# Distance transposes moved ahead, the joined row read by TensorE, the last top-k passes reordered and the last norm cut into five groups

## The chip, the cores and the metric

One core of a Trainium2 chip runs the whole program. The metric is the device time of one execution in microseconds (us). Before the change it is 742.16 us (median of 3 runs, 742.09 to 743.59).

## The reference

The reference is a chain of six layers on an input x of 2 sequences by 1024 positions by 256 features, each followed by a layer norm of x plus the layer's output:

```python
x = _layernorm(x + _L0_attn_ref(x, Wqkv, Wout))            # segment attention, 16 heads
x = _layernorm(x + _L0_xattn_ref(x, ctx_1024))             # softmax attention over the context
x = _layernorm(x + _L0_ffn_ref(x, W_r, W_k, W_v, ...))     # gated feed-forward
x = _layernorm(x + _L1_attn_ref(x, gate_W, value_W, ...))  # nine shifted copies of v, sigmoid gates, a norm
x = _layernorm(x + _L1_xattn_ref(ctx_1024, x))             # time warping, below
x = _layernorm(x + _L1_ffn_ref(x, patterns, ...))          # three top-k stages, below
```

Two layers matter here. The time warping (`_align_one`) takes the Euclidean distances D between the context rows (154 per sequence) and the 1024 positions, runs the recursion `R[i,j] = D[i,j] + min(R[i-1,j], R[i,j-1], R[i-1,j-1])`, walks back along the cheapest path, and adds the context rows met on the path to each position. The last layer averages gelu(x @ patterns) over the positions, keeps the top 256 of 2048, multiplies by a 1024 by 2048 matrix, keeps the top 128 of 1024, takes a softmax-weighted sum of values, multiplies by a third matrix, keeps the top 256 of 2048 and adds one row of 256 features to every position of the sequence.

## The kernel before

Everything stays in SBUF; the 2048 rows of x are 16 tiles of 128 rows (`X`), and their transpose is in `XT[0]` and `XT[1]`. Each engine has its own hand-written program, and the engines are tied by counting semaphores. An engine runs its program strictly in order. PSUM has eight banks: `TP[0]`, `TP[1]` for transposes and `M[0]` to `M[5]`.

**The stage of distances.** The fourth layer works on four groups `g` of 512 positions. TensorE makes the gate products, ScalarE the sigmoids (`gs`), VectorE the products and sums (`pr`, `acc`); `turn_mixed(g)` turns the sum back on TensorE, and `mixed_norm(g, step)`, six steps on VectorE with two short waits for GpSimd, leaves the normed rows in `X`. For the distances a group needs three things: its four tiles turned again ("x" in the list `DIST`: two transposes a tile on TensorE, a copy by ScalarE, `x_copy`), the squares of the turned tiles (ScalarE), and for each of two arms (the context read forwards, `r` = 0, and backwards, `r` = 1) a product of 77 rows by 512 positions, with the squares summed by a product with `nhalves` ("d"). ScalarE applies a relu and a square root and leaves the distances in `Drow`. SyncE's queue then stores each of the eight pieces to DRAM (`wave_d`) in a skewed layout and loads it back into `Dw`, 4 arms by 4 quarters of the sweep.

**The sweep.** VectorE makes 108 steps; in each step, 16 lanes of every arm advance one row of one 64-column chunk (a minimum, a scan, and a shuffle between lanes). Beside it TensorE and ScalarE turn the results of 8 (at the end 4) steps at a time into two flags per cell (`CHUNKS`), and SyncE stores the flags to `wave_r` at the ends named in `FLUSH`. The two arms meet in one row of the table: the function `joined` copied it to `J` by two small DMAs per lane, 32 in all, on SyncE's queue between the flag stores. After the sweep the last flags are stored, then the flags of every third row are loaded as `RR` (`rr_ld`), and VectorE finds the crossing in `J` (`jsum`, `jtop`, `jat`), makes the jump table `Zi` from `RR` in three scans, and four engines walk back, one arm each.

**The last layer.** Sequence 1 follows sequence 0 through three top-k searches (stages IN, PROC, OUT). Each search is eight passes; a pass is a `count` on VectorE, a small product (`hop`) on TensorE and a `climb` on VectorE; `ties` and `pick_out` end it. Between them TensorE has other work in a fixed order: `chosen` (8 products of one column), `out_product` (8 products of 256 columns per sequence, then a gelu on ScalarE), `make_row`, `process_row`, `output` (one product of 256 columns for each of 16 blocks `q`), and `stay_warm`, products whose result nobody reads. `process(1, ...)` is five multiply-and-sum instructions of 2048 elements on VectorE. `SHARE` blocks of the last output are made by VectorE (`output_share`). Then the last norm: four groups of four tiles, moments on VectorE, the power on GpSimd, the scaling on ScalarE, and one store per group.

Of the kernel before, what the change touches and what calls it, by code (L numbers as in the profile page):

```python
# [23 lines left out]
P = 128  # L24
# [6 lines left out]
def decoder(nc, x, x_t, ctx_in, ctx_back, ctx_t, w_qkv_t, w_out_t, w_r_t, w_k_t, w_v_t, mu_r, mu_k, gate_w_t, value_w_t, gamma, beta,  # L31
# [27 lines left out]
    with ExitStack() as top:  # L59
# [5 lines left out]
        def sem(name):  # L65
# [86 lines left out]
        J = sb(b_mem, "J", [B, 2, L + 1])  # L152
# [20 lines left out]
        beyond_pw = sb(p_mem, "beyond_pw", [P, 4 * L])  # L173
# [68 lines left out]
        ZB, KB = M[5], M[0]  # L242

# [21 lines left out]
        big_ok = sem("big_ok")  # L265
        sq_sum = sem("sq_sum")
        sq_sb, ah_sb, d_mm, d_sq, d_rt, dw_fill, big_st, wr_pad = (
            sem(n) for n in ("sq_sb", "ah_sb", "d_mm", "d_sq", "d_rt", "dw_fill", "big_st", "wr_pad"))
# [6 lines left out]
        FLUSH = (0, 32, 64, 96, T)  # L275
        assert T == CHUNKS[-1][1] + 4
        rw_st = sem("rw_st")
        ALL_ROWS = 16 * ARMS * (len(FLUSH) - 1)
        rr_ld = [sem(f"rr_ld{k}") for k in range(3)]
        pad_ok, io_f, p_ok, jn_ld, jn_ok, z_ok = (sem(n) for n in ("pad_ok", "io_f", "p_ok", "jn_ld", "jn_ok", "z_ok"))  # L280
        chased = [sem(f"chased{a}") for a in range(ARMS)]
        row_cp, en_mm, zc_ok, z_mm = sem("row_cp"), sem("en_mm"), sem("zc_ok"), sem("z_mm")
# [9 lines left out]
        out_st, x_end = sem("out_st"), sem("x_end")  # L292
# [17 lines left out]
        DIST = (("x", 0), ("x", 1), ("d", 0), ("x", 2), ("d", 1), ("x", 3), ("d", 2), ("d", 3))  # L310
# [8 lines left out]
        SHARE = 5  # L319
# [70 lines left out]

        @block.sync
        def _(sp):
# [22 lines left out]
            sp.wait_ge(big_ok, 1)  # L415
# [3 lines left out]
            sp.wait_ge(consts, 2)  # L419
            for a in range(1, ARMS, 2):  # L420
                sp.dma_start(wave_r[a, LEAD:LEAD + 1, 0:W], ones[0:1, 0:W]).then_inc(wr_pad, 16)
# [3 lines left out]
            def lanes_of(a, l0, n):  # L425
                return bass.AP(tensor=wave_d.tensor, offset=wave_d.offset + ((a * C + l0) * T + LEAD - SKEW * l0) * W,
                               ap=[[W, HF], [(T - SKEW) * W, n], [1, W]])

            sp.wait_ge(big_st, 16)
            for g in range(NG):  # L430
                b, h = g // 2, g % 2
                for r in range(2):
                    a, l0 = 2 * b + r, C // 2 * (1 - h if r == 0 else h)
                    sp.wait_ge(d_rt, 2 * g + r + 1)
                    sp.dma_start(lanes_of(a, l0, C // 2), Drow[:, a, l0:l0 + C // 2, :]).then_inc(dw_st[a], 16)
            for c in range(4):
                sp.wait_ge(dw_fill, c + 1)
                for a in range(ARMS):
                    sp.wait_ge(dw_st[a], 32)
                    sp.dma_start(Dw[32 * a:32 * a + C, 1 + TC * c:1 + TC * (c + 1), :].rearrange("p t w -> p (t w)"),  # L440
                                 wave_d[a * C:(a + 1) * C, TC * c:TC * (c + 1), :].rearrange("p t w -> p (t w)")).then_inc(dw_ld[c], 16)
# [3 lines left out]
            def joined(p):  # L445
                t, c0 = HF - 1 + LEAD - SKEW * p, 1 + W * (C - 1 - p)
                sp.wait_ge(w_row, t + 1)
                for r in range(2):
                    sp.dma_start(J[:, r, c0:c0 + W], Rw[32 * r + p:32 * r + p + 65:64, t + 1, 1:W + 1]).then_inc(jn_ld, 16)

            for n in range(len(FLUSH) - 2):
                t0, t1 = FLUSH[n], FLUSH[n + 1]
                if t1 == 96:
                    for p in range(C - 1, 3, -1):
                        joined(p)
                sp.wait_ge(fl_sb, 3 * sum(c1 <= t1 for _, c1 in CHUNKS))
                for a in range(ARMS):
                    sp.dma_start(swept(a, t0, t1), flag_words(t0, t1)[32 * a:32 * a + C]).then_inc(rw_st, 16)
            for p in range(3, -1, -1):
                joined(p)  # L460
            sp.wait_ge(fl_sb, 3 * len(CHUNKS))
            sp.wait_ge(fl_end, 2)
            for a in range(2):
                sp.dma_start(swept(a, FLUSH[-2], T), flag_words(FLUSH[-2], T)[32 * a:32 * a + C]).then_inc(rw_st, 16)
            sp.wait_ge(wr_pad, 16 * B)
            sp.wait_ge(pad_ok, 1)
            sp.wait_ge(rw_st, ALL_ROWS)
            for k in range(3):
                for a in range(2):
                    sp.dma_start(RR[32 * a:32 * a + RC, k, :], every_third(wave_r, a, k)).then_inc(rr_ld[k], 16)  # L470
            sp.wait_ge(jn_ld, 32 * C)
# [12 lines left out]
            for g in range(NG):  # L484
                sp.wait_ge(xo[6], min(4 * g + 4, NT - 2))
                if g == NG - 1:
                    sp.wait_ge(x_end, 2)
                sp.dma_start(ot[:, 4 * g:4 * g + 4, :], X[:, 4 * g:4 * g + 4, :]).then_inc(out_st, 16)
            sp.wait_ge(out_st, 16 * NG)
# [26 lines left out]
        def _(pool):  # L516
# [19 lines left out]
            nc.gpsimd.memset(bigt[:, :], BIG).then_inc(big_ok, 1)  # L536
# [16 lines left out]
            nc.gpsimd.memset(J[:, :, 0:1], BIG).then_inc(pad_ok, 1)  # L553
# [31 lines left out]
            def inv_std_shift(g):  # L585

                c = slice(4 * g, 4 * g + 4)
                pool.wait_ge(vr[6], g + 1)
                nc.gpsimd.tensor_tensor(rstd[:, c], ve[:, c], nhalf[:, :], ALU.pow).then_inc(sd[6], 1)
                nc.gpsimd.tensor_scalar(nmean[:, c], mv[:, c, 0], -1.0, None, ALU.mult).then_inc(sd[6], 1)  # L590
                pool.wait_ge(sd[6], 3 * g + 2)
                nc.gpsimd.tensor_tensor(shift[:, c], nmean[:, c], rstd[:, c], ALU.mult).then_inc(sd[6], 1)
# [7 lines left out]
            for g in range(2):  # L600
                inv_std_shift(g)
            row_added(1, range(NT - 3, NT))
            for g in range(2, NG):
                inv_std_shift(g)
# [3 lines left out]
        def _(act):  # L608
# [85 lines left out]
            for what, g in DIST:  # L694
                if what == "x":
                    for t in range(4 * g, 4 * g + 4):
                        x_copy(TP_X4, 0, t)
                    act.wait_ge(tp_out, TP_X4 + 4 * g + 4)
                    for k in range(2):
                        nc.scalar.activation(XT[1][:, k, G * g:G * g + G], XT[0][:, k, G * g:G * g + G], ACT.Square).then_inc(sq_sb, 1)  # L700
                else:
                    b, h = g // 2, g % 2
                    for r in range(2):
                        u, a = 2 * g + r, 2 * b + r
                        act.wait_ge(d_mm, u + 1)
                        nc.scalar.activation(M[u % 4][0:HF, :], M[u % 4][0:HF, :], ACT.Relu, scale=-1.0, bias=aah[0:HF, a:a + 1]).then_inc(d_sq, 1)
                        act.wait_ge(d_sq, u + 1)
                        half = Drow[:, a, 0, 0:1]
# [16 lines left out]
            for a in range(2, ARMS):  # L725
                act.dma_start(swept(a, FLUSH[-2], T), flag_words(FLUSH[-2], T)[32 * a:32 * a + C]).then_inc(rw_st, 16)
# [1322 lines left out]
```

## Time and profile before

| | |
|---|---|
| median of 3 runs | 742.16 us |
| profiled execution, its own time | 744.22 us |
| its span, first to last instruction | 742.5 us |
| TensorE busy | 612.5 us (82%) |
| VectorE busy | 496.4 us (67%) |
| ScalarE busy | 247.9 us (33%) |
| GpSimd busy | 75.1 us (10%) |
| chain that ended last | TensorE 51%, VectorE 33%, "issue" 8%, ScalarE 3%, DMA 3% |
| mean granted TensorE clock | 0.921 |

The span is the stretch that the trace covers; the profiled execution's own time is 1.72 us longer than its span, and 2.06 us above the median of the other runs. Busy shares are means over stages with different limits, so they do not say what a change in one stage is worth.

### The profile page before, as it was taken

What the parts mean: (1) busy time and instruction counts of PE and PEld (TensorE: products, weight loads), DVE (VectorE), ACT (ScalarE), POOL (GpSimd) and SP (SyncE); (2) the same over time, 40 slices, a digit from 0 to 9 for tenths busy, and PEclk for the clock granted to TensorE, in tenths of its full rate; (3) what the DMA queues carried; (4) which work ended last, traced back from release to release, by engine and by line L of the source; (5) the groups of instructions that cost most, each with busy time, mean ns of one, the idle gap of its engine ahead of it and who ended that gap; (6) DMA issues with size and microseconds to landing.
All of it is one profiled execution on the core that took longest, in us unless ns stands there. A gap on an engine that the chain in (4) does not pass through costs nothing.

```text
span 742.5 us, 8056 instructions
## 1 busy us (share of the span) xinstructions
PE 612.5 (82%) x2172; PEld 332.1 (45%) x2173; DVE 496.4 (67%) x1664; ACT 247.9 (33%) x604; POOL 75.1 (10%) x129
## 2 busy tenths in 40 slices
PE   7986889799899999996955676047999999999982
PEld 3432768576444434443322223045555445454661
DVE  2986767948637898898308998773814136567766
ACT  1665053431433332233542334011233434431104
POOL 2000111101100000001630000030101000000025
PEclk9999899899999999998997999556999999989896
DMA  9900000000000000000138221720002904500003
GB/s 300 311 1 0 1 1 1 0 1 0 1 0 2 0 0 1 0 1 0 25 74 178 29 29 26 198 85 2 0 0 107 400 4 165 232 0 1 1 0 113
DMA packets 31756, 42.57 MB, mean 57 GB/s; under 512 B 13940, under 2 KB 27560, under 8 KB 29408
## 3 DMA queue, kind: packets, MB, share of 16 engines
q1 hardware_dynamic: 31062, 41.32, 18.2%
q10 hardware_dynamic: 650, 0.74, 0.4%
q8 instruction: 18, 0.29, 0.2%
q14 instruction: 26, 0.21, 0.1%
HBM read 35.14 MB, written 6.90 MB: 57 GB/s over the span
## 4 chain that ended last, share of the span: by engine, by line
PE 51%; DVE 33%; issue 8%; ACT 3%; DMA 3%; SPq 1%; POOL 0%; ACTq 0%; DVEq 0%; POOLq 0%
PE PS L815 18%; PE PS L1217 8%; PE PS L1214 7%; DVE Rw L1575 4%; DVE stat L1311 4%; DVE acc L1548 3%; PE PS L1028 2%; PE PS L1019 2%; DVE Rw L1571 2%; DVE X L1340 2%; DVE pr L1544 2%; DVE cmax L1392 1%; PE PS L1023 1%; PE PS L844 1%; PE PS L1181 1%
## 5 line engine op out<-in xcount | busy, mean ns | idle before, releaser
L815 PE MATMUL PS<-XT,gateT 128*128 128x512 f32 x288 | 124.3, 592 | 0.8 <-ACT Vh L687 0.8
L815 PEld LDWEIGHTS PS<-XT,gateT 128*128 128x128 f32 x288 | 54.4, 190 | 68.5 <-issue 68.5
L692 ACT ACTIVATE gs<-PS 128x512 f32<-128x512 f32 x72 | 43.1, 599 | 87.9 <-PE PS L815 84.5
L541 POOL TENSOR_TENSOR rstd<-ve,nhalf 128x4 f32<-128x4 f32 x24 | 29.0, 1208 | 390.0 <-DVE ve L1316 390.0
L1217 PE MATMUL PS<-XT 128*128 128x512 f32 x128 | 66.7, 603 | 0.0
L1214 PE MATMUL PS<-XT 128*128 128x512 f32 x128 | 65.5, 593 | 0.6 <-ACT XT L614 0.6
L774 ACT ACTIVATE PS<-PS 128x512 f32<-128x512 f32 x64 | 37.2, 582 | 75.5 <-PE PS L1217 75.5
L1544 DVE TENSOR_TENSOR pr<-gs,Vh 128x512 f32<-128x512 f32 x64 | 43.7, 686 | 16.9 <-ACT gs L692 16.9
L614 ACT COPY XT<-PS 128x256 f32<-128x256 f32 x80 | 27.1, 371 | 64.5 <-PE PS L808 64.4
L1028 PE MATMUL PS<-iotaf,ones 1*128 x52 | 15.0, 355 | 35.9 <-DVE Zi L1645 26.5
L1067 PE MATMUL PS<-Rw,identx 128*128 128x512 f32 (+1 forms) x28 | 15.5, 638 | 27.8 <-DVE Rw L1575 27.8
L1548 DVE TENSOR_TENSOR acc<-acc,pr 128x512 f32<-128x512 f32 x56 | 38.3, 684 | 0.0
L1575 DVE TENSOR_TENSOR_SCAN Rw<-Dw,Rw 128x64 f32<-128x64 f32 x107 | 37.6, 352 | 0.2
L1569 DVE TENSOR_TENSOR Dw<-Rw 128x64 f32<-128x64 f32 x108 | 24.3, 225 | 18.4 <-DMA Dw<-wave_d 14.5
L1217 PEld LDWEIGHTS PS<-XT 128*128 128x128 f32 x128 | 22.9, 190 | 26.8 <-issue 26.8
L807 PE MATMUL PS<-identx,X 128*128 128x128 f32 x80 | 23.9, 307 | 11.1 <-ACT XT L614 8.3
L1214 PEld LDWEIGHTS PS<-XT 128*128 128x128 f32 x128 | 23.2, 190 | 21.1 <-issue 20.7
L1833 DVE SCALAR_TENSOR_TENSOR cdump<-pwt_sb,krow 128x2048 bf16<-128x2048 f32 x13 | 29.0, 2289 | 3.6 <-ACT krow L742 3.6
L1311 DVE BATCH_NORM_STATS2 stat<-res 128x6 f32<-128x256 f32 x88 | 30.9, 413 | 0.6
L1340 DVE TENSOR_SCALAR X<-res,mv,rstd 128x256 f32<-128x256 f32 x80 | 27.9, 411 | 3.6 <-POOL rstd L541 3.4
L1028 PEld LDWEIGHTS PS<-iotaf,ones 1*128 1x128 f32 x52 | 12.9, 306 | 38.3 <-issue 38.3
L815 PE MATMUL PS<-XT,wsT 128*128 128x512 f32 x64 | 28.5, 595 | 0.9 <-ACT XT L614 0.9
(306 smaller groups left out, 1092.0 us busy)
## 6 DMA issues: line engine op xcount, KB each, us to landing
pwt_sb<-fn_process_input_weights SPq DMA_DIRECT2D x13, 1024.0 KB, 7.3
procT<-_process_input_weights_t SPq DMA_DIRECT2D x1, 3072.0 KB, 23.8
gateT<-in_L_attn_gate_W_t SPq DMA_DIRECT2D x1, 2304.0 KB, 11.4
XT<-in_x_t SPq DMA_DIRECT2D x4, 512.0 KB, 7.7
X<-in_x SPq DMA_DIRECT2D x1, 2048.0 KB, 14.3
XT<-n_L_ffn_input_patterns_t SPq DMA_DIRECT2D x1, 2048.0 KB, 14.3
op<-in_L_ffn_output_patterns SPq DMA_DIRECT2D x1, 2048.0 KB, 14.4
out<-X SPq DMA_DIRECT2D x4, 512.0 KB, 3.0
```

The source lines that it names most:

```text
L541: nc.gpsimd.tensor_tensor(rstd[:, 4 * g:4 * g + 4], ve[:, 4 * g:4 * g + 4], nhalf[:, :], ALU.pow).then_inc(made, 1)
L692: nc.scalar.activation(gs[:, u % 4, :], M[u % 4], ACT.Sigmoid).then_inc(g_sig, 1)
L774: nc.scalar.activation(M[u % 2], M[u % 2], ACT.Gelu, accum_out=acts[:, b, q, h:h + 1]).then_inc(a_gelu, 1)
L815: last = nc.tensor.matmul(dst, a, b_, start=i == 0, stop=i == len(parts) - 1)
L1028: last = nc.tensor.matmul(KB[:, r:r + 1], ones[0:1, :], iotaf[:, bass.ds(z, 1)], start=True, stop=True)
L1214: nc.tensor.matmul(M[u % 2], ipT[:, 0, P * q:P * q + P], XT[1][:, 0, span], start=True, stop=False)
L1217: nc.tensor.matmul(M[u % 2], ipT[:, 1, P * q:P * q + P], XT[1][:, 1, span], start=False, stop=True).then_inc(a_mm, 1)
L1311: tick(V.bn_stats(stat[:, j, :], src(j)))
L1340: V.tensor_scalar(X[:, t, :], res[:, g % 2, j, :], mv[:, t, 0:1], rstd[:, t:t + 1], ALU.subtract, ALU.mult).then_inc(xo[n], 1)
L1544: V.tensor_tensor(dst, gs[:, u % 4, :], Vh[:, c, b, v0:v0 + G], ALU.mult).then_inc(g_mul, 1)
L1548: tick(V.tensor_tensor(acc[:, g % 2, c, :], acc[:, g % 2, c, :], pr[:, (u - 1) % 4, :], ALU.add))
L1575: V.tensor_tensor_scan(Rw[:, t + 1, 1:W + 1], Dw[:, t, :], Dw[:, t + 1, :], Rw[:, t + 1, 0:1] if t else 0.0, ALU.min, ALU.add).then_inc(w_ ...
```

## The change

1. The order on TensorE and ScalarE around the distances: the single list `DIST` becomes `DIST_PE` and `DIST_ACT`. The tiles of the three finished groups are turned before `turn_mixed(3)`; the distances of groups 0 to 2 follow while VectorE norms group 3. The sum over the two halves of the squares is made by VectorE for every group (`square_sum`), between the steps of `mixed_norm(3, ...)`, so each unit "d" has one `nhalves` product.
2. The last distance piece is stored by ScalarE's queue, and the `Dw` loads of arms 2 and 3 go there too (`wave_load`), as do the loads and stores that `last_rows` groups.
3. The joined row: per lane and arm side, one product of two identity columns with 64 columns of `Rw` on TensorE, into PSUM (`JOINED`); ScalarE copies one side to `J`, VectorE reads the other in PSUM. The 32 small DMAs are gone.
4. `FLUSH` has one more end; after the sweep only steps 100 to 107 are stored, and the first columns of `RR` are loaded before that store has landed.
5. The order of TensorE's and VectorE's work in the last top-k passes, with four more `stay_warm` products and one fewer; `SHARE` goes from 5 to 3; the last norm runs in groups of 4, 4, 4, 2 and 2 tiles, of which VectorE scales the last two.

```diff
-        FLUSH = (0, 32, 64, 96, T)
+        FLUSH = (0, 32, 64, 88, 100, T)
+        EARLY = 100
+        SOON = W * ((EARLY - SLOTS) // SKEW + 1)
...
-        DIST = (("x", 0), ("x", 1), ("d", 0), ("x", 2), ("d", 1), ("x", 3), ("d", 2), ("d", 3))
+        DIST_PE = [("x", 0), ("x", 1), ("x", 2), ("mixed", 3)] + [("d", u) for u in range(5)] + [("x", 3)] + [("d", u) for u in range(5, 8)]
+        DIST_ACT = ([("x", 0), ("x", 1), ("x", 2), ("square", 0), ("square", 1), ("d", 0), ("square", 2)] + [("d", u) for u in range(1, 4)]
+                    + [("x", 3), ("square", 3)] + [("d", u) for u in range(4, 8)])
...
-        SHARE = 5
+        SHARE = 3
+        ENDS = ((0, 4), (4, 8), (8, 12), (12, 14), (14, 16))
+        BY_ACT = 3
...
+        def lane_store(eng, u):
+            g, r = u // 2, u % 2
+            b, h = g // 2, g % 2
+            a, l0 = 2 * b + r, C // 2 * (1 - h if r == 0 else h)
+            eng.wait_ge(big_st, 48)
+            eng.dma_start(lanes_of(a, l0, C // 2), Drow[:, a, l0:l0 + C // 2, :]).then_inc(dw_st[a], 16)
+
+        def wave_load(eng, c, arms):
+            eng.wait_ge(dw_fill, c + 1)
+            for a in arms:
+                eng.wait_ge(dw_st[a], 32)
+                eng.dma_start(Dw[32 * a:32 * a + C, 1 + TC * c:1 + TC * (c + 1), :].rearrange("p t w -> p (t w)"),
+                              wave_d[a * C:(a + 1) * C, TC * c:TC * (c + 1), :].rearrange("p t w -> p (t w)")).then_inc(dw_ld[c], 16)
+
+        def last_rows(eng, arms):
+
+            eng.wait_ge(fl_sb, 3 * len(CHUNKS))
+            eng.wait_ge(fl_end, 2)
+            for a in arms:
+                eng.dma_start(swept(a, EARLY, T), flag_words(EARLY, T)[32 * a:32 * a + C]).then_inc(rw_end, 16)
+            eng.wait_ge(pad_ok, 1)
+            eng.wait_ge(big_st, 48)
+            eng.wait_ge(rw_st, MOST_ROWS)
+            for a in arms:
+                eng.dma_start(RR[32 * a:32 * a + RC, 0, 0:SOON], every_third(wave_r, a, 0)[:, 0:SOON]).then_inc(rr_ld[0], 16)
+            eng.wait_ge(rw_end, 16 * ARMS)
+            for a in arms:
+                eng.dma_start(RR[32 * a:32 * a + RC, 0, SOON:], every_third(wave_r, a, 0)[:, SOON:]).then_inc(rr_ld[0], 16)
...
+            for u in range(2 * NG - 1):
+                sp.wait_ge(d_rt, u + 1)
+                lane_store(sp, u)
             for c in range(4):
-                sp.wait_ge(dw_fill, c + 1)
...
+                wave_load(sp, c, range(2))
             sp.wait_ge(d_mm, 2 * NG)
             sp.dma_start(ipT[:, :, :], halved(in_pat_t)).then_inc(ld_ip, 16)
...
-                for r in range(2):
-                    sp.dma_start(J[:, r, c0:c0 + W], Rw[32 * r + p:32 * r + p + 65:64, t + 1, 1:W + 1]).then_inc(jn_ld, 16)
...
+            act.wait_ge(d_rt, 2 * NG)
+            lane_store(act, 2 * NG - 1)
+            for c in range(4):
+                wave_load(act, c, range(2, ARMS))
+            def joined_out(n):
+                act.wait_ge(jn_mm, C * (n + 1))
+                nc.scalar.copy(J[:, 1 + 512 * n:513 + 512 * n], JOINED[0][:, 512 * n:512 * n + 512]).then_inc(jn_sb, 1)
...
             for c, (t0, t1) in enumerate(CHUNKS):
+                if c == len(CHUNKS) - 1:
+                    joined_out(0)
...
+            joined_out(1)
+            last_rows(act, range(2, ARMS))
...
+            def joined(p):
+
+                t, c0 = HF - 1 + LEAD - SKEW * p, W * (C - 1 - p)
+                pe.wait_ge(w_row, t + 1)
+                for r in range(2):
+                    nc.tensor.matmul(JOINED[r][:, c0:c0 + W], ident[:, 32 * r + p:32 * r + p + 65:64], Rw[:, t + 1, 1:W + 1],
+                                     start=True, stop=True).then_inc(jn_mm, 1)
...
-            stay_warm(1, M[3])
+            stay_warm(2, M[3])
             hop(1, IN, 1)
             chosen(0, 0, 2)
             hop(1, IN, 2)
-            chosen(0, 2, 5)
+            chosen(0, 2, 4)
+            stay_warm(1, M[3])
             hop(1, IN, 3)
-            chosen(0, 5, NP_)
-            hop(1, IN, 4)
+            chosen(0, 4, NP_)
             stay_warm(1, M[3])
...
+            for n in range(4, PASSES):
+                hop(1, IN, n)
+                out_product(0, 2 * n - 8, 2 * n - 6)
             ties_hop(1, IN)
-            out_product(0, 6, 8)
             make_row(1, ROW_BANKS[1][0:1])
+            hop(0, OUT, 0)
             out_columns(0)
-            hop(0, OUT, 0)
             make_row(1, ROW_BANKS[1][1:2])
             hop(0, OUT, 1)
             make_row(1, ROW_BANKS[1][2:])
+            hop(0, OUT, 2)
             pe.wait_ge(a_gelu, 4 * NQ)
-            process_row(0, 6)
-            hop(0, OUT, 2)
-            process_row(6, NQ)
+            process_row(0, NQ)
             stay_warm(1, M[1])
             process_columns()
             stay_warm(2, M[0])
-            most(1)
             turn_keys(1, PROC)
             hop(1, PROC, 0)
+            most(1)
             stay_warm(1, M[0])
             hop(1, PROC, 1)
+            stay_warm(1, M[0])
...
-            for g in range(NG // 2, NG):
+            def square_sum(g):
                 dve.wait_ge(sq_sb, 2 * g + 2)
                 both = XT[1][:, :, G * g:G * g + G]
                 V.tensor_tensor(both[:, 0, :], both[:, 0, :], both[:, 1, :], ALU.add).then_inc(sq_sum, 1)
 
+            square_sum(0)
+            for step in range(6):
+                mixed_norm(NG - 1, step)
+                if step == 1:
+                    square_sum(1)
+                elif step == 4:
+                    square_sum(2)
+            square_sum(3)
```

## Rows read from the trace of the kernel before

**Rows 1.** Busy time by stage: stretch, its length, then each engine, clock, DMA share.

```profile
520.00:640.00 120.00, 118.40 (x354) 60.06 (x353) 55.61 (x175) 44.24 (x130) 6.06 (x18) 1.00 0.34 133
```

**Rows 2.** The chain that ended last, around the start of the sweep: start, length, what.

```profile
384.73 2.59 DMA wave_d<-Drow
...
387.34 3.60 DMA Dw<-wave_d
```

**Rows 3.** Timeline 344 to 359 us: start, length, engine, line, [idle before, releaser].

```profile
344.12 0.69 DVE L1544 TENSOR_TENSOR pr<-gs,Vh 128x512 f32<-128x512 f32 x1
...
348.26 1.43 DVE L1311 BATCH_NORM_STATS2 stat<-PS 128x6 f32<-128x256 f32 x4 [2.06 <-PE PS L990]
...
348.74 0.74 ACT L614 COPY XT<-PS 128x256 f32<-128x256 f32 x2 [6.93 <-PE PS L808]
...
349.95 0.80 ACT L614 COPY XT<-PS 128x256 f32<-128x256 f32 x2 [0.47 <-PE PS L808]
...
358.28 1.38 DVE L1340 TENSOR_SCALAR X<-res,mv,rstd 128x256 f32<-128x256 f32 x4 [1.12 <-POOL rstd L541]
```

**Rows 4.** Timeline of TensorE, one unit of the distances of the later groups.

```profile
378.07 1.88 PE L1019 MATMUL PS<-XT,ctxT 128*77 128x512 f32 x4
379.79 1.02 PE L1023 MATMUL PS<-XT,nhalves 128*77 128x512 f32 x2
```

**Rows 5.** Stretches of 1 us: PE, PEld, DVE, ACT, POOL busy, clock, DMA share.

```profile
346.00:347.00 1.00, 0.75 (x4) 0.75 (x5) 0.20 (x1) 0.00 (x0) 0.00 (x0) 0.50 0.00 0
...
356.00:357.00 1.00, 1.00 (x4) 0.33 (x3) 0.93 (x7) 0.00 (x0) 0.00 (x0) 1.00 0.00 0
```

**Rows 6.** DMA issues of the whole trace: count, size of one, us to landing.

```profile
XT<-n_L_ffn_input_patterns_t SPq DMA_DIRECT2D x1, 2048.0 KB, 14.3
...
out<-X SPq DMA_DIRECT2D x4, 512.0 KB, 3.0
```

**Rows 7.** The chain after the sweep.

```profile
462.60 0.49 SPq L449
...
467.94 2.14 DMA wave_r<-tail
...
470.85 3.20 DMA RR<-wave_r
```

**Rows 8.** Timeline 461 to 469 us of ScalarE, its queue, and VectorE.

```profile
461.03 0.41 ACT L722 ACTIVATE tail<-tail 128x256 f16<-128x256 f16 x1
462.04 1.87 ACTq L726 DMA_DIRECT2D wave_r<-tail  x2
...
468.57 1.21 DVE L1588 TENSOR_TENSOR jsum<-J 2x1024 f32<-2x1024 f32 x1 [6.61 <-DMA J<-Rw]
```

**Rows 9.** Timeline of TensorE in the last top-k searches.

```profile
664.08 0.20 PE L1117 MATMUL PS<-digit,cnt 128*128 128x17 bf16 x1 [0.33 <-DVE above L1777]
...
670.25 0.29 PE L1124 MATMUL PS<-level,later 128*128 128x16 f32 x2
...
712.60 0.18 PE L1117 MATMUL PS<-digit,cnt 128*128 128x17 bf16 x1
...
713.63 0.18 PE L1117 MATMUL PS<-digit,cnt 128*128 128x17 bf16 x1
```

**Rows 10.** Timeline of VectorE in the same stretch.

```profile
672.72 0.48 DVE L1777 TENSOR_SCALAR_CACHE_REDUCE above<-seekrow,floor 128x256 bf16<-128x256 f32 x1 [1.53 <-ACT seekrow L768]
...
679.48 0.18 DVE L1784 SCALAR_TENSOR_TENSOR reach<-PS,floor 128x17 f32<-128x17 f32 x1 [1.11 <-PE PS L1117]
```

**Rows 11.** Stretches of 5 us in the last layer.

```profile
665.00:670.00 5.00, 5.00 (x15) 3.62 (x15) 2.49 (x19) 0.00 (x0) 0.00 (x0) 0.54 0.00 0
...
690.00:695.00 5.00, 4.90 (x15) 2.90 (x16) 4.15 (x28) 3.13 (x4) 0.00 (x0) 0.51 0.00 0
```

**Rows 12.** The chain at the end of the program.

```profile
724.77 0.84 DVE oshare L1870
...
736.23 1.04 POOL rstd L589
```

More of the change, by code:

```diff
@@ L599, in _ @@
             row_added(0, range(TB))
[L600 to L603, printed above, removed]
+            inv_std_shift(0)
+            row_added(1, range(*ENDS[-1]))
+            for g in range(1, len(ENDS)):
                 inv_std_shift(g)
@@ L701, in _ @@
                 else:
+                    g, r = n // 2, n % 2
                     b, h = g // 2, g % 2
[L703 to L708, printed above, removed]
-                        first, step = ((C - 1 - C // 2 * h) * W, [[-W, C // 2], [1, W]]) if r == 0 else (C // 2 * h * W + W - 1, [[W, C // 2], [-1, W]])
-                        nc.scalar.activation(bass.AP(tensor=half.tensor, offset=half.offset + first, ap=[half.ap[0]] + step),
-                                             M[u % 4][0:HF, :].rearrange("p (c w) -> p c w", w=W), ACT.Sqrt, scale=2.0).then_inc(d_rt, 1)
+                    a = 2 * b + r
@@ L1072, in _ @@
                 nc.tensor.matmul(left[:, 0:n], nident[:, :], Dw[:, t0:t1, :], start=False, stop=True).then_inc(fl_mm, 1)
+                while lane >= 0 and HF + LEAD - SKEW * lane <= t1:
+                    joined(lane)
+                    lane -= 1
+            while lane >= 0:
+                joined(lane)
+                lane -= 1
             pe.wait_ge(fl_sb, 3 * len(CHUNKS))
@@ L1945, in _ @@
             count(0, OUT, 0)
-            out_values(0)
             out_low(0, 0)
             climb(0, OUT, 0)
+            out_values(0)
             count(0, OUT, 1)
             out_low(0, 1)
-            out_bits(0)
             climb(0, OUT, 1)
             count(0, OUT, 2)
-            process(1, range(1))
+            out_bits(0)
+            out_low(0, 2)
+            column_keys(0, OUT, zval[:, 0, :])
             climb(0, OUT, 2)
-            process(1, range(1, ON_DVE[1]))
+            process(1, range(ON_DVE[1]))
             proc_values(1)
@@ L1962, in _ @@
                     column_keys(1, PROC, pact[:, 1, :])
-                    out_low(0, 2)
-                    column_keys(0, OUT, zval[:, 0, :])
                 elif n == 1:
@@ L2005, in _ @@
             output_share()
-            for g in range(NG):
+            for g in range(len(ENDS)):
                 last_norm(g)
-            last_apply()
+            for g in range(BY_ACT, len(ENDS)):
+                last_apply(g)
         block_stack.close()
```

260 lines of the change are left out of this document (122 added, 138 removed).

## The prediction

> **What bounds the kernel now.** I first read the busy time by stage. From 520 to 640 us TensorE is busy 118.40 of 120 us at full clock [rows 1]; nothing of the change is in that stage, so it only moves. What the change touches lies in four places outside it, and there no engine is full: the time goes in hand-overs, which the chain of what ended last shows.
>
> Before the sweep, the last piece of distances is stored from 384.73 us, and the first quarter of `Dw` has landed at 390.94 [rows 2]. The pieces come late because TensorE and ScalarE stand idle while VectorE finishes group 3: ScalarE waits 6.93 us until 348.74 and copies its first turned tiles only then, although groups 0 to 2 were ready [rows 3].
>
> After the sweep, the chain runs through SyncE's queue, which still issues small copies of the joined row from 462.60 us; the last flag store starts at 467.94 and `RR` lands at 474.05 [rows 7].
>
> In the top-k searches TensorE and VectorE hand over to each other about once a microsecond [rows 9], and in part of it TensorE is granted only half its clock: 0.54 in 665 to 670 us and 0.51 in 690 to 695 [rows 11].
>
> At the end VectorE is on the chain with `output_share` and the moments, then GpSimd's power [rows 12], and the last store.
>
> **Part 1, distances.** ScalarE may start when the last gate product is done, at 344.12 + 0.69 = 344.8 us [rows 3]. Twelve tiles are six pairs; pairs start 1.2 us apart at half clock (348.74 to 349.95), the last takes 0.74 to 0.80 [rows 3]: all copied by 344.8 + 6.0 + 0.8 = 351.6. `turn_mixed(3)` now stands behind them. TensorE reaches it near 350.9, and it took about 2 us at half clock (VectorE waited 2.06 us for it [rows 3]): 352.9. VectorE has `square_sum(0)` first, which waits for two squares of ScalarE (about 0.6 each, scaled from 0.41 for 256 columns [rows 8]) and takes 0.69 [rows 3]: 353.5. The norm took 11.4 us (348.26 to 358.28 + 1.38 [rows 3]); `square_sum(1)` adds 0.7, `square_sum(2)` falls into the wait of 1.12 us before the last step [rows 3]. Group 3 is ready at 353.5 + 11.4 + 0.7 = 365.6, against 359.7 before. So the moved step makes group 3 6 us later. It is covered: TensorE has five units "d" to do meanwhile.
>
> A unit with one sum product takes 1.72 + 0.86 = 2.6 us at full clock (378.07 to 379.79, then to 380.81) [rows 4]. Eight are 20.6. The four units of groups 0 and 1 had a second sum product, so 4 times 0.86 = 3.4 us of work is gone too. The clock is 0.50 at 346 and 1.00 from 356 us [rows 5]; up to 356 I take half rate, which costs (356 − 352.9)/2 = 1.5 us. The four last tiles are two pairs with little to overlap, 2.0 us. Units end at 352.9 + 20.6 + 2.0 + 1.5 = 377.0; the tiles are wanted at 352.9 + 13 + 1.5 = 367.4, after 365.6. With relu and root (1.3 us from the unit's end in the old trace too, 383.4 to 384.73) the last piece is ready at 378.3: 6.4 us earlier. If the tiles were late by 3 us, or the clock came back early, this is 3.5 to 8.
>
> The store and first load took 384.73 to 390.94, 6.2 us [rows 2]. Now arms 2 and 3 go through ScalarE's queue, so the store no longer has them behind it, but SyncE has issued eight loads of arms 0 and 1 and then `ipT`, 2048 KB that take 14.3 us [rows 6], about when the last store begins. Before, `ipT` stood behind all `Dw` loads. Nothing in the trace shows two queues meeting here. Bounds: 1 us saved (fewer bytes are left to load), or `ipT` first (the rival below). Near the first end I take 0.7 us lost. Part 1: 6.4 − 0.7 = 5.7 saved, range 3 to 8.
>
> The Trainium skill, "DMA: Bandwidth & Descriptors", section "Issuing engines are not separate DMA queues", says that transfers started by different engines end on the same 16 engines and interleave. By that rule a second queue gives the last load no lane of its own; taken as fair halves it would make my 0.7 about 3.
>
> **Part 2, joined row and last flags.** The sweep itself gets no instruction and no wait. TensorE gets 32 products of 64 columns, two passes each. A pass is not in the trace: at least 64/512 of 0.43 us, 0.05 (a quarter of 1.72 is a pass of 512 columns [rows 4]), at most 0.15 (0.29 for two passes of the `later` product [rows 9]). I take 0.08, nearer the column count, hence 0.3 a lane. Six lanes stand ahead of the last flags where TensorE has no slack: 1.9 us. The last flags end at 461.44 now [rows 8], so 463.3. Four more lanes and ScalarE's copy: 464.3. ScalarE then issues two stores; before, two took 1.87 us [rows 8], for 12 steps each; for 8 steps I take 1.2: 465.5. Landing 2.14 and the rest of `RR` 3.20 [rows 7] with hand-overs: 471.0, against 474.07. VectorE no longer waits 6.61 us for `J` [rows 8]; its four steps of about 1.2 us end near 469.4, ahead of `RR`. Saved: 3.0. Bounds: passes of 0.15 and issues of 0.93 leave 0.7; passes of 0.05 and short issues give 4.3.
>
> **Part 3, searches.** From the hop of pass 4 to the ties 6.2 us go by (664.08 to 670.25), at half clock. At full clock a pass takes 1.03 us (712.60 to 713.63) [rows 9], and two output products of 256 columns (0.43 each, half of 0.86 [rows 4]) fit into it: 4.1 us, so 2.1 saved. Then `count(0, OUT, 0)` no longer waits 1.53 us for the gelu [rows 10], as all `out_product` are done before the ties. `hop(0, OUT, 2)` no longer stands behind six `process_row`: VectorE's wait of 1.11 us is gone [rows 10]. Against that, `out_bits`, `out_low(0, 2)` and `column_keys` come ahead of `process`, about 1.0 us. Sum 2.1 + 1.5 + 1.1 − 1.0 = 3.7. This needs the clock to stay up; three `stay_warm` products of 0.43 are new before pass 4, in gaps where TensorE waited. If it falls as now, eight products at 0.86 to 1.0 make four passes of 2.0, 8.2 us: 2.0 lost, and the rest saves 2.4: 0.4 in all. I take 3.7. After `process` one more `stay_warm` at half clock ([rows 11], 690 us) may delay a hop by up to 1 us: 0.5 lost. One `output` fewer before `out_product(1)`: 0.4 saved.
>
> **Part 4, last norm.** `SHARE` 3 frees VectorE of two steps of 0.84 [rows 12], and gives TensorE two products of 0.43, so the row of sequence 1 is 0.9 late (728.6). VectorE norms sequence 0 meanwhile. Its adds start near 729.0 instead of 729.9, and from there it has 8 tiles in three groups instead of two: a fixed part of about 0.7 more, cancelled by GpSimd's shorter turn (only the power, 1.04 [rows 12], ahead of the last scaling). I take 0.9 for the earlier start, and 0.7 for a last store of 256 KB instead of 512 KB, which lands in 3.0 [rows 6]. Saved 1.6, range 0.5 to 2.5.
>
> **Sum.** 5.7 + 3.0 + 3.7 − 0.5 + 0.4 + 1.6 = 13.9 us. The profiled execution has 744.22 us (span 742.5 and 1.7 outside it), which becomes 730.3; the median of the runs is 2.06 lower, so 742.16 − 13.9 = 728.3.
>
> **The rivals.**
> - *The clock falls in the searches as before*: part 3 gives 0.4 instead of 3.7, time 731.6. For it: TensorE's work there stays thin. Against: the added products. 25%.
> - *Half clock longer in the distances.* Twelve tiles of transposes now come first, and in the old trace the clock rose to full only at 356, after the first "d" products began at 353. If it rises that much after the new ones begin, a little under 3 us, that is 356 again; if one more stretch like it passes, 359, and 1.5 us more: 729.8. 12%. The Trainium skill, "TensorE: Matmul & The Clock Gate", section "Part 4: PE-mode transpose", says that transposes do not count as busy for the clock. By that rule the tiles in front do nothing for it.
> - *`ipT` ahead of the last load*: issued near 379, 14.3 us [rows 6], landed at 393.3, the sweep at 394 instead of 385. Time 728.3 + 9 = 737.3; half of it, 732.8. Against: `Dw` is on the other queue. 10%, most of it below 735.
> - *Slower than before*: the thin stretch 345 to 353 leaves TensorE at half clock through the units. Each unit costs 2.6 more; it decides above 13.9/2.6 = 5.4 units beyond the first. With all eight, 19 us more: 747. Against: the old trace regained full clock within 3 us of such units. 3%.
>
> **How the numbers follow.** The forecast has 43% (its own range 726 to 731), the three milder rivals 47%, slower 3%; 5% for savings beyond the bounds' middle (under 723), 2% for no change. The range for 8 in 10 is 722.5 to 734.5. No change means within 0.2%, 1.5 us, about what a measurement can tell. Faster 0.95, same 0.02, slower 0.03.
>
> **What would show it.** The last store of `Drow` about 6.4 us earlier, counted from the last gate product; the sweep's first step 5.7 earlier; the sweep still 70 us; last flags about 2 us later after the sweep's end, `RR` about 3 earlier; no wait for `J`; full clock between 662 and 670 on the old scale; `process(1)` without a gap; last norm ending 1.6 earlier relative to the last `kept`. The prediction is wrong if the tiles of group 3 come after TensorE has run out of units, if the first quarter of `Dw` takes far over 7 us, or if half clock remains in the searches.

## The result and the profile after

The changed kernel takes 733.85 us (median of 4 runs, 733.67 to 737.82), against 742.51 for the kernel before on the same chip: ratio 0.989 (95% interval 0.986 to 0.993), 8.7 us less. The forecast was 728.3, 13.9 us less. The profiled execution takes 733.97 us, its span is 732.3 (742.5 before), the mean granted clock 0.925 (0.921). Of all executions in this document one was in a slower state (775.85 us at a mean clock of 0.826, in experiment 3), and its ratio leaves it out.

The span is cut at marks which both traces have. Left: us from the mark before. Right: what the change saved in that stretch.

| up to | before | after | saved | forecast |
|---|---|---|---|---|
| last gate product on VectorE (`pr`) starts (nothing changed ahead of it) | 344.12 | 343.03 | 1.1 | 0 |
| last piece ready, its store starts | 40.6 | 33.05 | 7.6 | 6.4 |
| first scan of the sweep | 6.56 | 13.90 | −7.3 | −0.7 |
| jump table done | 95.55 | 90.74 | 4.8 | 3.0 |
| searches of sequence 1 start | 172.54 | 172.47 | 0.1 | 0 |
| values of `process(1)` done | 29.40 | 26.56 | 2.8 | 3.7 |
| ties of stage OUT, sequence 0 | 11.57 | 9.94 | 1.6 | −0.5 |
| last `kept` done | 21.87 | 22.71 | −0.8 | 0.4 |
| end | 20.28 | 19.90 | 0.4 | 1.6 |

Behind the last gate product 9.1 us are saved. The spans differ by 10.2 us, more than the medians, because the traced execution of the kernel before lies 1.7 us above its median.

One line holds most of the miss: the two DMAs ahead of the sweep. The chain of the kernel after, against [rows 2] (start, length, what):

```profile
376.08 7.05 DMA wave_d<-Drow
...
383.15 6.48 DMA Dw<-wave_d
...
389.98 0.30 DVE Rw L1625
```

The same store took 2.59 us before [rows 2], and the load 3.60. The timeline of the two issuing queues (start, length, queue, line) shows what else was under way:

```profile
373.87 3.65 SPq L412 DMA_DIRECT2D Dw<-wave_d  x8
376.08 0.63 ACTq L406 DMA_DIRECT2D wave_d<-Drow  x1
376.81 9.47 ACTq L412 DMA_DIRECT2D Dw<-wave_d  x8
377.57 0.41 SPq L472 DMA_DIRECT2D XT<-n_L_ffn_input_patterns_t  x1
```

SyncE had started all eight loads of arms 0 and 1 by 377.5 us, and `ipT` at 377.6, before the last store had ended. Busy time by stretch (stretch, length, engines, clock, DMA share, GB/s), while the last store runs, after and then before:

```profile
376.00:383.10 7.10, 0.00 (x0) 0.00 (x0) 0.00 (x0) 0.05 (x1) 6.49 (x5) 0.59 1.12 148
```

```profile
384.70:387.30 2.60, 0.00 (x0) 0.00 (x0) 0.00 (x0) 0.00 (x1) 0.00 (x0) 0.81 0.74 159
```

The engines move about 150 GB/s in both, at a DMA share of 0.74 before and 1.12 after. The store's 154 KB in 7.05 us are 22 GB/s, so after the change most of it belongs to others. From issue to landing, against [rows 6]:

```profile
XT<-n_L_ffn_input_patterns_t SPq DMA_DIRECT2D x1, 2048.0 KB, 16.4
Dw<-wave_d SPq DMA_DIRECT2D x8, 108.0 KB, 5.2
Dw<-wave_d ACTq DMA_DIRECT2D x8, 108.0 KB, 9.7
```

The distances themselves went nearly as forecast. Timeline, against [rows 3] (`L1020` is `turn_mixed(3)`, `L1600` is `square_sum(0)`, `L1048` the first unit "d", `365.81` the last four tiles):

```profile
343.74 0.65 ACT L626 COPY XT<-PS 128x256 f32<-128x256 f32 x2 [3.02 <-DVE pr L1587]
...
349.99 1.92 PE L1020 MATMUL PS<-identx,acc 128*128 128x128 f32 x8
...
351.68 0.69 DVE L1600 TENSOR_TENSOR XT<-XT 128x512 f32<-128x512 f32 x1 [6.58 <-ACT XT L713]
351.69 1.84 PE L1048 MATMUL PS<-XT,ctxT 128*77 128x512 f32 x2
...
365.81 0.65 ACT L626 COPY XT<-PS 128x256 f32<-128x256 f32 x2 [1.51 <-PE PS L838]
```

After the sweep, against [rows 7, 8], timeline of the joined row:

```profile
455.77 1.06 PE L1091 MATMUL PS<-Rw,identx 128*2 128x64 f32 x16
...
462.24 0.58 ACT L732 COPY J<-PS 2x512 f32<-2x512 f32 x1 [0.20 <-PE PS L1091]
462.30 0.84 ACTq L420 DMA_DIRECT2D wave_r<-tail  x2
463.04 1.21 DVE L1639 TENSOR_TENSOR jsum<-J 2x1024 f32<-2x1024 f32 x1 [2.41 <-ACT J L732]
...
467.99 0.66 DVE L1651 TENSOR_TENSOR code<-RR,iotam 128x1024 f16<-128x1024 f16 x1
```

A pass of 64 columns takes 0.066 us (1.06/16), a flag store issues in 0.42 (0.84/2). VectorE takes up `RR` (`L1651`) straight behind its own steps, without a wait: `RR` is no longer last, the joined row is.

In the searches the clock still falls. The first stretch at half clock begins where it began before, 3.9 us behind the start of the searches (3.4 before), but it lasts from 657.1 to 660.5 us, where it was 662.8 to 669.6. The second is from 694.7 to 698.0 us, much later than the one from 690.1 to 696.9 before: 41.5 us behind the start instead of 30.7. Stretches of TensorE at half clock, and timeline rows of two output products at half clock, then at full:

```profile
657.00:660.00 3.00, 3.00 (x11) 2.34 (x11) 1.75 (x9) 0.00 (x0) 0.00 (x0) 0.52 0.00 0
...
694.00:698.00 4.00, 4.00 (x16) 3.46 (x16) 0.23 (x1) 0.00 (x0) 0.00 (x0) 0.58 0.00 0
```

```profile
658.40 2.06 PE L1224 MATMUL PS<-owT,agg 128*128 128x256 f32 x4
...
661.39 1.11 PE L1224 MATMUL PS<-owT,agg 128*128 128x256 f32 x4
```

At the end, against [rows 12], the timeline and one stretch:

```profile
719.20 2.49 DVE L1938 TENSOR_TENSOR res<-orow,X 128x256 f32<-128x256 f32 x4 [0.26 <-ACT orow L809]
719.24 1.83 POOL L610 TENSOR_TENSOR res<-X,orow 128x256 f32<-128x256 f32 x2 [0.88 <-ACT orow L809]
...
727.42 1.95 SPq L500 DMA_DIRECT2D out<-X  x3
727.73 0.74 DVE L1948 TENSOR_SCALAR X<-res,mv,rstd 128x256 f32<-128x256 f32 x2 [0.27 <-POOL rstd L601]
```

```profile
728.50:730.00 1.50, 0.00 (x0) 0.00 (x0) 0.00 (x0) 0.00 (x0) 0.00 (x0) 0.50 1.03 342
```

VectorE's four adds take 2.49 us, beside GpSimd's two adds of the same kind in their first 1.83 us. In the kernel before, VectorE's four took 1.42 us and GpSimd's began behind them:

```profile
729.89 1.42 DVE L1885 TENSOR_TENSOR res<-orow,X 128x256 f32<-128x256 f32 x4
...
731.65 2.09 POOL L597 TENSOR_TENSOR res<-X,orow 128x256 f32<-128x256 f32 x3
```

Three of the five stores, 1024 KB, are issued from 727.42 on.

### The profile page after: what moved, and what is told of

Read it like the earlier page. It is cut to its first block, busy times and chain, and to the rows that moved or that the text cites. A ratio compares the mean times of both kernels' runs of the same rounds, so it can differ in the third digit from the quotient of the medians.

```text
span 732.3 us, 8185 instructions
## 1 busy us (share of the span) xinstructions
PE 614.3 (84%) x2240; PEld 335.2 (46%) x2241; DVE 496.0 (68%) x1668; ACT 248.4 (34%) x607; POOL 74.5 (10%) x124
## 4 chain that ended last, share of the span: by engine, by line
PE 54%; DVE 33%; issue 7%; DMA 3%; ACT 2%; POOL 0%; SPq 0%; POOLq 0%; DVEq 0%; ACTq 0%
PE PS L845 19%; PE PS L1260 8%; PE PS L1257 8%; DVE Rw L1625 4%; DVE acc L1591 3%; DVE stat L1351 3%; PE PS L1054 2%; PE PS L1048 2%; DVE Rw L1621 2%; DVE X L1383 2%; DVE pr L1587 2%; PE PS L1241 2%; DVE cmax L1435 1%; PE PS L1204 1%; PE PS L874 1%
## 6 DMA issues: line engine op xcount, KB each, us to landing
op<-in_L_ffn_output_patterns SPq DMA_DIRECT2D x1, 2048.0 KB, 13.9
```

## The experiments

Three sets of four kernels, each set on one chip beside the kernel before, whose medians were 744.4, 747.3 and 743.2 us; so kernels are compared by ratio, and stretches by trace. The intervals of the ratios are 4 to 9 us wide, so what is worth a few us is read from the traces, one for each kernel. "Base" is the third kernel of the first set, with both kinds of DMA held back.

**1. What stands before the last store.** Four kernels, each the changed one with only the queues edited. `ipT` held back until the first quarter of `Dw` is there:

```
             sp.wait_ge(d_mm, 2 * NG)
+            sp.wait_ge(dw_ld[0], 16 * ARMS)
             sp.dma_start(ipT[:, :, :], halved(in_pat_t)).then_inc(ld_ip, 16)
```

> The changed kernel, with one more wait: the load of ipT (2048 KB) is issued only when the first quarter of Dw has landed. The mark is the time from the last root (start of the last store to wave_d) to the sweep's first step: 6.3 us before the change, 13.6 after it. Theory A (ipT alone takes the 7.3 us): the mark falls to about 7 and the ratio to the kernel before to about 0.980. Theory B (the eight loads of arms 0 and 1 that SyncE issues ahead of the last store take it): the mark stays at 11 to 13, since ipT was issued 1.5 us after the store only; ratio 0.987. Both in part: 9 to 11.

Instead of `ipT`, the loads of quarters 1 to 3 held back, in SyncE's queue (shown) and in ScalarE's alike:

```
-            for c in range(4):
-                wave_load(sp, c, range(2))
+            wave_load(sp, 0, range(2))
             sp.wait_ge(d_mm, 2 * NG)
             sp.dma_start(ipT[:, :, :], halved(in_pat_t)).then_inc(ld_ip, 16)
+            sp.wait_ge(dw_ld[0], 16 * ARMS)
+            for c in range(1, 4):
+                wave_load(sp, c, range(2))
```

> The changed kernel, with the first quarter of Dw (108 KB for each arm) alone ahead, then ipT, and the other three quarters of all arms issued on both queues only when the first quarter has landed. Theory A (ipT): nothing is mended, the mark stays at 13 us, ratio 0.989 as after the change. Theory B (the loads ahead): the last store takes about 2.6 us again instead of 7.05; its load still meets ipT, so the mark is 7 to 10 us; ratio 0.981 to 0.985. Delayed later quarters must not be seen: the second is wanted 17.5 us after the sweep starts.

Both (the base):

> The changed kernel, with only the first quarter of Dw ahead; the later quarters and then ipT are issued when it has landed. Both theories say that the mark comes back to 6.3 us or a little less (the loads of arms 0 and 1 have landed by then, so only 216 KB are left instead of 432): 5.5 to 6.3, ratio 0.979 to 0.980, and a time of about 726 us. If it stays above 8, two queues at once are slow in themselves.

And everything on SyncE's queue in the old order, last store ahead of all loads, `ipT` last:

```
-            for u in range(2 * NG - 1):
+            for u in range(2 * NG):
...
-                wave_load(sp, c, range(2))
+                wave_load(sp, c, range(ARMS))
```

> The changed kernel, with all eight stores and all sixteen loads on SyncE's queue in the order of the kernel before (quarter by quarter, all four arms), ipT last; nothing is held back. Theory A and theory B: mark 6.3 us as before, ratio 0.980. If the mark stays far above, the loss has another cause than the order of the queues (GpSimd's memsets, which now run at the same time, or the DRAM side).

| | median, us | ratio, interval | store + load, us |
|---|---|---|---|
| `ipT` late | 730.03 | 0.981 (0.979 to 0.984) | 9.5 |
| loads late | 731.30 | 0.983 (0.981 to 0.986) | 10.1 |
| both late | 726.09 | 0.978 (0.972 to 0.984) | 5.0 |
| one queue | 728.41 | 0.980 (0.977 to 0.984) | 6.2 |

The chain's store and load, in this order of kernels:

```profile
373.49 6.53 DMA wave_d<-Drow
380.04 2.95 DMA Dw<-wave_d
```

```profile
376.50 7.63 DMA wave_d<-Drow
384.16 2.50 DMA Dw<-wave_d
```

```profile
376.55 2.59 DMA wave_d<-Drow
379.16 2.38 DMA Dw<-wave_d
```

```profile
375.05 2.60 DMA wave_d<-Drow
377.67 3.64 DMA Dw<-wave_d
```

With only the loads in front, the last store takes 6.5 us, nearly the 7.05 of the changed kernel. With the loads late it takes 7.6, where I expected 2.6: `ipT` is then issued 1.3 us ahead of the store (375.23 us), and in the changed kernel 1.5 us behind it. With neither in front it takes 2.6, as before. The load behind it takes 6.48 us only where both are under way (2.95 and 2.50 with one). Each edit alone wins 3.4 to 4.1 of the 13.5 us, both together 8.6. So in the changed kernel the loads delay mainly the store, and `ipT` mainly the load behind it.

The old order on one queue gives 2.6 us for the store too, with sixteen loads issued right behind it. GpSimd's work beside the store is not the cause: with both late it is busy for 2.53 of the 2.60 us. With both late, store and load are 1.2 us quicker than before the change (6.2 [rows 2]), which is the first bound of the forecast (1 us saved); up to the first scan it is 6.1 us in that trace, against 6.56.

**2. Is `RR` or the joined row last?** On the base, the early columns of `RR` are no longer loaded ahead of the last flags:

```
+            eng.wait_ge(rw_end, 16 * ARMS)
             for a in arms:
                 eng.dma_start(RR[32 * a:32 * a + RC, 0, 0:SOON], every_third(wave_r, a, 0)[:, 0:SOON]).then_inc(rr_ld[0], 16)
-            eng.wait_ge(rw_end, 16 * ARMS)
```

> The kernel with the loads of arms 0 and 1 and ipT both held back, and now the early columns of RR (those that do not need the last flags) are loaded only after the last flags have landed. Reading of the trace after: the joined row (ScalarE's copy of J, then VectorE's steps) ends last there, at 8.2 us after the sweep, so RR has slack and nothing changes: at most 1 us more, about 726. Rival, the forecast's own step: RR lands last, and the eight loads then behind each other cost 1 to 2 us more.

Ratio 0.978 (0.974 to 0.982), as the base. First scan to jump table 91.63 us against 90.92, 0.7 more. VectorE's wait for it (engine, line, releaser, us, times, longest):

```profile
DVE code L1655 <- DMA RR<-wave_r: 0.8, 1, 0.8
```

So in the changed kernel the joined row ends last, and `RR` has little slack: without its early load it comes last, by 0.8 us.

**3. More products to keep the clock up.** On the base:

```
             chosen(0, 0, 2)
+            stay_warm(1, M[3])
...
             hop(1, IN, 3)
+            stay_warm(1, M[3])
...
-            chosen(1, 0, NP_)
+            chosen(1, 0, NP_ // 2)
             output(0, 0, 1)
+            chosen(1, NP_ // 2, NP_)
+            stay_warm(1, M[3])
             out_product(1, 0, LANES)
```

> Same base (726.1). Two more stay_warm products among the passes of hop(1, IN) and one, with half of chosen(1), put where TensorE waits ahead of out_product(1). If TensorE falls to half clock at 656 and 695 us of the trace after because it is thin there, full clock stays through both stretches: about 2 us in the first and 1.5 us in the second, 722 to 723. Rival: the fall does not come from thin work and the products only stand in front of others: 0 to 0.5 us more.

Ratio 0.973 (0.967 to 0.978), not apart from the base's. From the start of sequence 1's searches to the last `kept` it takes 58.8 us against 57.9. The second fall comes all the same (between 686 and 690 us, in the base's trace too). The first fall is absent from the base's trace too, so that half tells nothing. The rival holds for the second fall: 0.9 us of added work (it said up to 0.5), no clock gained.

**4. Who adds the row in the last norm.** On the base, VectorE makes all eight adds:

```
-            OWN = range(TB, ENDS[-1][0])
+            OWN = range(TB, NT)
...
-            row_added(1, range(*ENDS[-1]))
```

> Same base. In the last norm VectorE does all eight adds of sequence 1 and GpSimd none. Theory: the four adds on VectorE took 2.49 us instead of 1.42 because GpSimd's two ran at the same time. Then four take 1.42 again and six about 2.2: the last norm ends 0.3 us earlier at most, 725.8, and the row of the adds shows 0.36 us each. Rival: they are slow because of their own operands; six then take 3.7 us and the end is 1.2 us later.

Ratio 0.975 (0.970 to 0.980). The adds, in the second trace of this kernel (set three):

```profile
716.64 1.44 DVE L1941 TENSOR_TENSOR res<-orow,X 128x256 f32<-128x256 f32 x4 [0.27 <-ACT orow L812]
```

0.36 us each again. Last `kept` to end 18.84 us against 19.89 in the base: 1.05 less, more than the 0.3 I expected. The last three stores are issued from 1.8 us ahead of the end of the last scaling on (723.80 against 725.64), where it was 1.05 ahead, and the last lands 3.1 us after it, not 3.8. The scaling itself ends 0.3 us earlier, as expected; the other 0.7 us come from the stores. Theory held, size missed.

**5. Part 3 alone undone.** On the base, TensorE's and VectorE's order in the searches as before the change:

```
-            for n in range(4, PASSES):
-                hop(1, IN, n)
-                out_product(0, 2 * n - 8, 2 * n - 6)
+            hop(1, IN, 4)
...
-            process(1, range(ON_DVE[1]))
+            process(1, range(1))
+            climb(0, OUT, 2)
+            process(1, range(1, ON_DVE[1]))
```

> Same base with the order of the searches as before the change, the last norm in the new groups. The traces give the new order 2.9 us up to the end of process(1), 1.6 more up to the ties, less 0.9 up to kept(1): 3.6 in all, and the forecast had 3.7 - 0.5 + 0.4 = 3.6. Expected: 3.6 us more than the base, 729.7. Rival: the gain is the clock's, which falls at other places from run to run, and the orders differ by under 1 us.

Ratio 0.980 (0.975 to 0.985). Start of sequence 1's searches to the last `kept`: 62.84 us, as in the kernel before (62.84), against 59.2 after and 57.9 in the base. Part 3 is worth 3.6 to 4.9 us, by how often the clock falls. The ratio, against the base's 0.978, would not show it.

**6. The changed kernel again.** No edit; the same text on a second chip.

> The changed kernel once more. In its first trace TensorE's granted clock fell to half at 657 and at 694 us; in the trace of the variant with late loads, which has the same instructions there, it fell at neither place. Theory: the places of the falls differ from execution to execution, so a second trace shows them elsewhere or not at all, and the searches take up to 3 us less or more; store and first load again take 13 to 14 us. Rival: the order of the instructions fixes them, and both falls come back at the same instructions.

734.92 us, ratio 0.987 (0.981 to 0.993). Store and first load: 13.4 us from the store's start to the first scan. My theory on the clock fell: both falls come back at the same instructions (stretch of the first below), and the stretch takes 59.22 us, as the first time (59.21).

```profile
659.00:662.00 3.00, 3.00 (x10) 2.04 (x10) 1.45 (x8) 0.00 (x0) 0.00 (x0) 0.50 0.00 0
```

Yet the order doesn't fix them alone. Twelve traces have the new order (experiment 3 with three products more): in eight the first fall comes, in four it does not; the second comes in eleven. The variant with late loads has neither, and takes 56.28 us. Two stretches of its trace, which lies 3 us earlier:

```profile
651.00:654.00 3.00, 2.75 (x22) 2.20 (x21) 2.31 (x17) 0.78 (x1) 0.00 (x0) 1.00 0.00 0
654.00:657.00 3.00, 3.00 (x16) 2.10 (x15) 2.48 (x13) 0.00 (x0) 0.00 (x0) 1.00 0.00 0
```

TensorE was as busy ahead of the place (2.75 of 3 us) as in the changed kernel (2.76 of 3 in 654 to 657). What decides between fall and no fall stays open; a fall costs 1.4 to 1.6 us.

**7. The best version beside it.** Both DMAs late and all adds on VectorE.

> Both loads held back, and VectorE does all eight adds of sequence 1 (the version timed best so far), beside the changed kernel on the same chip. Expected: 7 us less than the changed kernel (about 6.5 from store and load, 1 from the adds): ratio about 0.978 against 0.988. Rival: noise of that size between chips has made the versions look apart; they come out within 2 us of each other.

727.93 us, ratio 0.978 (0.973 to 0.983), 7.0 us less than the changed kernel on the same chip, as expected. The intervals of the two ratios still touch (up to 0.983, and from 0.981 on); the trace shows 5.4 us from the last store's start to the first scan instead of 13.4, and 18.9 us from the last `kept` to the end instead of 19.9.

**8. Part 4 alone undone.** On the base, `SHARE` 5, four groups, GpSimd negates the means and adds three rows:

```
-        SHARE = 3
-        ENDS = ((0, 4), (4, 8), (8, 12), (12, 14), (14, 16))
+        SHARE = 5
...
-            row_added(1, range(*ENDS[-1]))
+            row_added(1, range(NT - 3, NT))
```

> Both loads held back, and the last norm and its share of the products as before the change (SHARE 5, four groups, GpSimd negating the means and adding three rows). The forecast gave the new form 1.6 us; the trace after shows 0.4 from the last kept to the end. By the trace: 0.4 us more than with the new form, 20.3 us from kept to the end against 19.9. By the forecast: 21.5 us.

Ratio 0.980 (0.976 to 0.985). Last `kept` to end: 20.6 us, against 19.9 with the new form and 20.3 in the kernel before. The new form is worth 0.4 to 0.7, not 1.6.

**9. The second sum product.** On the base, one more product of sums in each of the four units of groups 0 and 1. It counts half of the squares twice, so these distances, and the result, are not those of the reference:

```
+                    if g < 2:
+                        nc.tensor.matmul(M[n % 4][0:HF, :], nhalves[:, 0:HF], XT[1][:, 1, G * g:G * g + G], start=False, stop=False)
```

> Both loads held back, and each of the four units of groups 0 and 1 gets a second sum product again (on data that makes the distances of these groups too small: the row of sums is counted once more in part). Theory of part 1: TensorE sets the pace of the units, so four products of 0.86 us make the last piece 3.4 us later, and about half of the 7.5 us gained there came from leaving them out. Rival: the units wait for the turned tiles of group 3 anyway and hide them: under 1 us later.

Ratio 0.981 (0.976 to 0.986). The chain, one unit (`L1056` is the added product):

```profile
354.61 1.72 PE PS L1052 x4
356.33 0.86 PE PS L1056 x2
357.19 0.86 PE PS L1057 x2
```

Last gate product to last store takes 34.3 us; 30.9 in experiment 6, where the clock came back at the same place (352 us in both, with the last gate product at 347.1). That is 3.4 us: TensorE sets the pace of the units, and the tiles of group 3 are in time.

## Why the forecast missed, step by step

**Part 1, pieces.** The mechanism was right. With the last gate products of the two traces laid on each other (1.1 us added to the trace after), the units began at 352.8 us (352.9 forecast), and group 3 was ready at 365.6, as forecast. The last piece was 7.6 us earlier (6.4), 3.4 of it from the sum products. Full clock was back at 354.4 instead of 356, worth 0.7, and the last four tiles kept TensorE for 1.5 us instead of 2.0.

**Part 1, "near the first end I take 0.7 us lost".** This is the step that failed: store and load cost 7.3 us more, so Part 1 brought 0.2 us instead of 5.7. The prediction named "the first quarter of `Dw` takes far over 7 us" as a sign of being wrong, and it came. No row stood behind the 0.7. I reasoned that the store no longer had two arms' loads behind it, and counted queues; by the four kernels of experiment 1, what counts is what has been handed to the 16 DMA engines when the store is issued. Before, one queue put the store ahead of every load. The change put half of the loads ahead of or beside it, and `ipT` ahead of the load that follows. The rival "`ipT` ahead of the last load" was the nearest: its times, 732.8 for half and 737.3, hold the 733.85 measured, and I gave it 10%. That it holds the number is in part luck: it looked at the load only, and at `ipT` only; experiment 1 shows that without `ipT` the loads still hold the store for 6.5 us.

The Trainium skill, "DMA: Bandwidth & Descriptors", section "Issuing engines are not separate DMA queues", says that transfers started by different engines interleave on the same engines. The trace agrees: 1.12 of DMA share and 7.05 us for a store of 2.59. Its fair halves, about 3 us by my reading, were the better price, and still under the 7.3 measured.

**Part 2.** 4.8 instead of 3.0. The last flags end 2.2 us after the sweep's last scan instead of 0.3, the 1.9 forecast, and VectorE's steps in the joined row end at 468.0, or 469.3 with the first scans laid on each other (469.4 forecast). The term that was off is `RR`, which I had at 471.0, behind them. ScalarE's copy of `J` does not delay the stores (SyncE's start at 462.06, ScalarE's at 462.30, beside the copy); I had put it and four lanes ahead of them, 1.0 us. Two issues take 0.84 instead of 1.2, and in experiment 2 the chain has 1.76 us for landing and 2.99 for `RR`, where I took 2.14 and 3.20. So `RR` is in time, and the joined row, forecast to end ahead of it, is last.

**Part 3.** 3.6 in all, and 3.7 − 0.5 + 0.4 = 3.6 forecast, but the parts differ: 2.8, +1.6, −0.8. The condition of the step, full clock, was not met, and half clock in the searches was named as a sign of being wrong. With the starts of the searches laid on each other (6.2 us added to the trace after), the first fall came at 663 us, as before, but full clock was back 3 us earlier, so 0.9 of the 3.7 was lost and not all. The half clock that stood at 690 to 697 us before did not come there, which gave 1.6 back. The fall at 694.7 cost 1.6 (57.9 us from the start of the searches to the last `kept` in the base with it, 56.3 in the trace without), and made a loss of 0.8 out of a gain of 0.8. The equal sum is luck to that extent. The rival for a clock that falls as before was priced wrongly: without the 2.1 and with 2.0 lost, its own terms leave 1.6 − 2.0 = −0.4 instead of 0.4, and 732.4 us instead of 731.6.

**Part 4.** 0.4 instead of 1.6. VectorE's adds began 6.8 us after the last `kept` instead of 7.7, the 0.9 forecast. Then two terms failed. GpSimd's two adds now stand beside VectorE's four, which take 1.07 us more (2.49 against 1.42 in the trace before, where GpSimd's began 1.8 us later); experiment 4 takes this back, and shows that it cost 0.3 us at the end of the last scaling. And a smaller last store did not land sooner: the end comes 3.8 us after the last scaling, and came 3.6 after it before. Three stores, 1024 KB at 342 GB/s, are 3 us of full DMA engines; before, two stores of 512 KB were the same 1024 KB.

The Trainium skill, "GPSIMD Engine Reference", section "1. Specifications", says that GpSimd shares its SBUF interfaces with VectorE and contends with VectorE's instructions that have two SBUF inputs. The adds are such instructions, and the traces agree: 0.62 us each on average beside GpSimd's adds, 0.36 without them.

**What is left over.** 5.5 us too few from Part 1 (6.6 from its DMAs, less 1.1 from its pieces), 1.2 from Part 4, and 1.8 more than forecast in Part 2: 4.9 us, the difference between 13.9 and the 9.1 that the traces show behind the last gate product, to a tenth.

## What to carry to other kernels

Before a transfer on the critical path is issued, list the transfers already handed to the DMA engines by every queue, not only by its own; moving a store to an idle queue buys nothing when others have filled the engines, and a wait in front of bulk loads can be worth more than a second queue. An edit that brings two engines to start the same kind of work at once should be priced with both running. And when a step is shortened, price the next one in line too: the joined row took the place of `RR`.

## What the runs showed of the hardware

**The clock can come back while TensorE only turns tiles.** In the kernel with `ipT` late, the granted clock fell at 343.9 us, at the end of the 3.7 us in which TensorE waited ahead of the turns, and was full again from 347, with nothing but `L838` and `L839`, products that turn tiles, in between; the first unit "d" began at 349.9. It did the same in experiments 6 and 9 (full from 352, the first unit at 354.5). In the best version's trace the same products ran at half clock from 349 to 355 and full clock came only at 358, in the first unit:

```profile
345.00:347.00 2.00, 1.87 (x8) 1.11 (x8) 0.00 (x0) 1.12 (x4) 0.00 (x0) 0.50 0.00 0
347.00:349.00 2.00, 1.72 (x10) 0.83 (x9) 0.00 (x0) 1.56 (x5) 0.00 (x0) 0.93 0.00 0
```

```profile
354.00:356.00 2.00, 1.87 (x10) 1.69 (x10) 0.00 (x0) 1.48 (x5) 0.00 (x0) 0.50 0.00 0
...
358.00:360.00 2.00, 2.00 (x5) 0.59 (x4) 1.93 (x10) 0.00 (x0) 0.50 (x1) 0.98 0.00 0
```

The time from last gate product to last store was 30.9 us with the one and 32.9 with the other. The Trainium skill, "TensorE: Matmul & The Clock Gate", section "Part 4: PE-mode transpose", says that transposes don't count as busy for the clock in the same way; the trace of the best version fits that, the one with `ipT` late does not, and there the measurement decides.

**Luck ahead of the change.** The last gate product began between 342.6 and 348.1 us in the traces, all in code that no kernel here touches. That spread of 5.5 us is as much as Part 1 was to bring, and the reason why stretches were compared, not spans alone.
